# A stream of 30 expert blocks: the second batch's results stored plainly and gathered by token

## What was changed

Both batches' results are stored in block order by SyncE and gathered by token by GpSimd; the second batch's gathers stand behind the last block's store. The blocks of both batches are one loop of 30, without a drain between. The second batch's projections are spread over pieces 2 to 13 (they were in 2 to 9), its sort starts at piece 18 (13) and is woven in in smaller portions, and its normalisation moves from VectorE to GpSimd, ahead of the scatter. The tiles of the first batch are summed in blocks 18, 20, 22 and 24, those of the second after the last block.

```diff
 QA = 0
-QS = QA + 13
+PREP = tuple(QA + 2 + (3 * i + 1) // 2 for i in range(NCHUNK // 4))
+QS = PREP[-1] + 5
...
-        ORDER = (0, 1, 2, 4, 5, 6, 7, 3)
+        ORDER = tuple(range(NT))
         TURN = {u: r for r, u in enumerate(ORDER)}
-        SUM_AT = {NBK + 7: 0, NBK + 10: 1, NBK + 12: 2}
-        did, didf = [sb(f"did{b}", [P, CH], U32) for b in range(RD)], sb("didf", [P, CH])
...
-              (xs[0][:, :, :], xs[1][:, :, :], h0[:, 0:2, :], xT_sb[:, 0:2, :], h0[:, 2:4, :], xs[0][:, :, :],
-               xs[1][:, :, :], h0[:, 0:2, :])]
+              (xs[0][:, :, :], xs[1][:, :, :], h0[:, 0:2, :], h0[:, 2:4, :])] * 2
...
             def store_y(n):
 
+                b, j = divmod(n, NBK)
                 sp_.wait_ge(s_ysb, n + 1)
-                sp_.dma_start(ys_d[0].rearrange("(n p c) q -> n p c q", p=P, c=CH)[n, :, :, :], ysb[n % RY]).then_inc(s_yst[n % RY], 16)
-
-            def back(u):
-
-                b, i = divmod(u, NT // NB)
-                for n in range(NB * NBK - RY, NB * NBK):
-                    sp_.wait_ge(*kept(n))
-                if u >= 5:
-                    sp_.wait_ge(s_ln["ln4"][0].sem, s_ln["ln4"][0].per * TURN[u - 5] + 2)
-                sp_.dma_start(yl[u], ys_d[b][0:2 * T, :].rearrange("(s p c) q -> p s c q", s=2, p=P)
-                              [:, :, CH * i:CH * (i + 1), :]).then_inc(s_yl[u - 4], 16)
+                sp_.dma_start(ys_d[b].rearrange("(n p c) q -> n p c q", p=P, c=CH)[j, :, :, :], ysb[n % RY]).then_inc(s_yst[n % RY], 16)
 
             def store(u):
                 r = TURN[u]
                 sp_.wait_ge(s_norm["ln4"], r + 1)
                 sp_.dma_start(out[:, CH * u:CH * (u + 1), :], o_sb[r % 4]).then_inc(s_out[r % 4], 16)
...
-            for b in range(NB):
-                last = NBK * (b + 1)
-                for n in range(NBK * b, last):
-                    if n % NBK == 0:
-                        load_x(n)
-                        load_x(n + 1)
-                    e = load_up(n)
-                    if n + 2 < last:
-                        load_x(n + 2)
-                    if 3 <= n < NBK + 3:
-                        store_y(n - 3)
-                    load_down(n, e)
-                    if n - 4 in SUM_AT and n < last - 1:
-                        store(SUM_AT[n - 4])
-            store(1)
-            store(2)
+            load_x(0)
+            load_x(1)
+            last = NB * NBK
+            for n in range(last):
+                e = load_up(n)
+                if n + 2 < last and (n + 2) // NBK == n // NBK:
+                    load_x(n + 2)
+                if n >= 3 and n != NBK + 2:
+                    store_y(n - 3)
+                load_down(n, e)
+                if n + 2 < last and (n + 2) // NBK != n // NBK:
+                    load_x(n + 2)
+                if n == NBK + 1:
+                    store_y(NBK - 1)
+                if n - 4 in SUM_AT:
+                    store(SUM_AT[n - 4])
+            for n in range(last - 3, last):
+                store_y(n)
             for u in range(NT // NB, NT):
-                back(u)
-            for u in ORDER[3:]:
                 store(u)
...
-            def experts(b):
-                first, last = NBK * FT * b, NBK * FT * (b + 1)
-                turn_x(NBK * b)
-                turn_x(NBK * b + 1)
-                up(first)
-                up(first + 1)
-                for q in range(first, last):
+            def experts():
+                last = NB * NBK * FT
+                turn_x(0)
+                turn_x(1)
+                up(0)
+                up(1)
+                for q in range(last):
                     n, f = divmod(q, FT)
                     if q + LAG < last:
                         up(q + LAG)
-                    if f == 1 and n + 2 < NBK * (b + 1):
+                    if f == 1 and n + 2 < NB * NBK:
                         turn_x(n + 2)
                     if q == QA:
                         attention(1, ps[7], 0)
                     if q == QA + 1:
                         attention(1, ps[7], 1)
-                    if QA + 2 <= q < QA + 2 + TC // 2:
-                        half(TC // 2 + q - QA - 2, ps[7], 1)
+                    if q in PREP:
+                        half(TC // 2 + PREP.index(q), ps[7], 1)
                     down(q)
-                    if f == 2 and n > NBK * b:
+                    if f == 2 and n > 0:
                         turn_y(n - 1)
-                    if q == QS + 3:
+                    if q == QS + 5:
                         ranks(1, ps[7])
-                turn_y(NBK * (b + 1) - 1)
+                turn_y(NB * NBK - 1)
...
-            def norm3(g):
-
-                b, i = divmod(g, TC // 2)
-                dve.wait_ge(s_ln3r, 4 * (g + 1))
-                for k in range(2):
-                    at = slice(2 * g + k, 2 * g + k + 1)
-                    ins = V.tensor_scalar(x3[b][:, 2 * i + k, 0:P], xp[:, g % 4, k, 0:P], rstd3[:, at], shift3[:, at],
-                                          ALU.mult, ALU.add)
-                ins.then_inc(s_ln3n, 1)
-                yield
...
             def finish(u):
...
-                dve.wait_ge((s_yget if b == 0 else s_yl)[u % 4], 16 * 2 * CH if b == 0 else 16)
+                dve.wait_ge(s_yget[u % 4], 16 * 2 * CH * (b + 1))
...
-                    if QA + 3 <= q < QA + 3 + TC // 2:
-                        weave(stats3(TC // 2 + q - QA - 3))
-                    if QA + 5 <= q < QA + 5 + TC // 2:
-                        weave(logits3(TC // 2 + q - QA - 5))
-                        weave(norm3(TC // 2 + q - QA - 5))
-                    advance(sort, {0: 7, 1: 6, 2: 4, 3: 6, 5: 7, 6: 7, 7: 5, 8: 5}.get(q - QS, 0))
+                    if q - 1 in PREP:
+                        weave(stats3(TC // 2 + PREP.index(q - 1)))
+                    advance(sort, {0: 7, 1: 6, 3: 4, 4: 6, 6: 4, 7: 4, 8: 4, 9: 4, 10: 4, 11: 4}.get(q - QS, 0))
                     if n in SUM_AT:
                         if f == 0:
...
+                if b == 1:
+                    pool.wait_ge(s_ln3r, 4 * (g + 1))
+                    L.tensor_tensor(lg[:, 2 * i:2 * i + 2, :], xp[:, g % 4, :, P:P + NE],
+                                    rstd3[:, at].unsqueeze(2).to_broadcast([P, 2, NE]), ALU.mult).then_inc(s_lg, 1)
+                    for k in range(2):
+                        c = slice(2 * g + k, 2 * g + k + 1)
+                        ins = L.tensor_scalar(x3[b][:, 2 * i + k, 0:P], xp[:, g % 4, k, 0:P], rstd3[:, c], shift3[:, c],
+                                              ALU.mult, ALU.add)
...
-            def put_y(n):
-
-                b = n // NBK
-                pool.wait_ge(s_ysb, n + 1)
-                pool.wait_ge(s_did, n + 1 - NBK)
-                for c in range(CH):
-                    L.indirect_dma_start(ys_d[b][:, :], bass.IndirectOffsetOnAxis(ap=did[n % RD][:, c:c + 1], axis=0),
-                                         ysb[n % RY][:, c, :], None).then_inc(s_ysc[n % RY], 16)
-
-            def get_y(lo, hi):
+            def get_y(b, lo, hi):
 
                 if lo == 0:
-                    for n in range(NBK - RY, NBK):
+                    for n in range((b + 1) * NBK - RY, (b + 1) * NBK):
                         pool.wait_ge(*kept(n))
-                    pool.wait_ge(s_pev, TC)
                 for i in range(lo, hi):
                     u, at = divmod(i, 2 * CH)
                     k, c = divmod(at, CH)
+                    if b == 1 and at == 0:
+                        pool.wait_ge(s_ln["ln4"][0].sem, s_ln["ln4"][0].per * u + 2)
                     at = CH * u + c
-                    L.indirect_dma_start(yl[u][:, k, c, :], None, ys_d[0],
-                                         bass.IndirectOffsetOnAxis(ap=pos[0][:, k, at:at + 1], axis=0)
+                    L.indirect_dma_start(yl[u][:, k, c, :], None, ys_d[b],
+                                         bass.IndirectOffsetOnAxis(ap=pos[b][:, k, at:at + 1], axis=0)
                                          ).then_inc(s_yget[u], 16)
 
             def experts():
-                for n in range(NB * NBK):
-                    for g in range(TC // 2):
-                        if (QA + 4 + g) // FT == n:
-                            norm3(TC // 2 + g)
-                    if n >= NBK + 1:
-                        put_y(n - 1)
-                    if 3 <= n - NBK < 11:
-                        get_y(3 * (n - NBK - 3), 3 * (n - NBK - 2))
-                    if 5 <= n < 13:
-                        scatter(1, 4 * (n - 5), 4 * (n - 4))
-                    if n in SUM_AT:
-                        ln_pool(pool, "ln4", TURN[SUM_AT[n]])
-                put_y(NB * NBK - 1)
-                get_y(24, 32)
-                for u in ORDER[3:]:
-                    ln_pool(pool, "ln4", TURN[u])
+                for g in range(TC // 2):
+                    norm3(TC // 2 + g)
+                scatter(1, 0, 2 * TC)
+                get_y(0, 0, 3 * 2 * CH)
+                ln_pool(pool, "ln4", 0)
```

(74 more changed lines are left out.)

## What the kernel has to compute

```python
x = layernorm(x + L0_attn(x))      # state-space mixer
x = layernorm(x + L0_ffn(x))       # gated adapters, top 2 of 8
x = layernorm(x + L1_attn(x))      # q k^T v without softmax
x = layernorm(x + L1_ffn(x))       # mixture of experts, below

def L1_ffn(x, router_w, w1, b1, w2, b2):             # 8 experts, 128 -> 512 -> 128
    probs = softmax(x @ router_w.T)
    wt, idx = top_k(probs, 2)
    wt = wt / (wt.sum(-1, keepdims=True) + 1e-9)
    out = 0
    for e in range(8):
        w_e = where(idx == e, wt, 0).sum(-1)
        out += w_e[:, None] * (relu(x @ w1[e].T + b1[e]) @ w2[e].T + b2[e])
    return out
```

## Where the time went without the edit

| | us |
|---|---|
| median of three runs (lowest, highest) | 662.0 (661.87, 662.85) |
| profiled execution's own time | 662.99 |
| its span | 661.3 |
| TensorE busy | 503.0 (76%) |
| VectorE busy | 420.8 (64%) |
| ScalarE busy | 371.3 (56%) |
| GpSimd busy | 323.9 (49%) |
| share of the chain that ended last: TensorE, GpSimd, VectorE | 41%, 21%, 14% |
| L1842, indirect stores of the second batch's results, 44 + 16 | 43.9 + 16.6 |

### Profiler output for the unedited kernel

How to read it: one execution, slowest core, us unless ns; L and a number is a source line. 1 busy time by engine, 2 the same in 40 slices (tenths; PEclk the granted TensorE clock), 3 DMA queues, 4 the chain that set the end, 5 groups by cost and what they waited for, 6 DMA issues and landing times.

```text
span 661.3 us, 8906 instructions
## 1 busy us (share of the span) xinstructions
PE 503.0 (76%) x2551; PEld 398.4 (60%) x2551; DVE 420.8 (64%) x1202; ACT 371.3 (56%) x736; POOL 323.9 (49%) x410
## 2 busy tenths in 40 slices
PE   3665889898989898784765896899968996886500
PEld 1644667686868687563644674688747885664300
DVE  3929789887887886677221388766654664564333
ACT  3255565848484845550311475598965984765404
POOL 0233743536353535553873061377000677777774
PEclk9677799989898987796756798999998997897855
DMA  7033506151415050400112555499736785664252
GB/s 241 24 121 99 202 15 210 28 192 46 155 33 185 18 201 9 145 1 16 46 47 87 177 160 161 145 290 304 237 128 223 245 252 164 183 203 138 72 171 80
DMA packets 31904, 90.16 MB, mean 136 GB/s; under 512 B 6752, under 2 KB 7232, under 8 KB 30480
## 3 DMA queue, kind: packets, MB, share of 16 engines
q1 hardware_dynamic: 26864, 79.23, 36.9%
q0 software_dynamic: 4992, 10.36, 4.7%
HBM read 65.82 MB, written 30.82 MB: 146 GB/s over the span
## 4 chain that ended last, share of the span: by engine, by line
PE 41%; POOL 21%; DVE 14%; issue 14%; ACT 7%; DMA 2%; SPq 0%; DVEq 0%; POOLq 0%; ACTq 0%
POOL y_back L1842 9%; PE ps L933 5%; PE ps L415 4%; PE ps L417 3%; PE ps L416 3%; DVE acc L1381 3%; PE ps L839 3%; ACT x L598 2%; POOL xs L1855 2%; PE ps L871 2%; PE ps L1058 2%; POOL rstdln L590 2%; PE ps L860 2%; PE ps L1055 2%; PE ps L857 2%
## 5 line engine op out<-in xcount | busy, mean ns | idle before, releaser
L1833 POOL DMA_INDIRECT x_sorted<-x,pos x64 | 62.9, 983 | 51.8 <-DVE le L70 24.6
L1842 POOL DMA_INDIRECT y_back<-z,did x44 | 43.9, 999 | 64.5 <-DVE z L1601 51.8
L1640 DVE TENSOR_TENSOR x_lo<-acc,x_hi 128x512 fp32r<-128x512 f32 x60 | 41.2, 686 | 41.9 <-ACT x_hi L1287 41.9
L598 ACT ACTIVATE x<-x,shiftln,rstdln 128x128 f32<-128x128 f32 x80 | 32.8, 483 | 56.6 <-POOL shiftln L592 56.6
L1381 DVE SCALAR_TENSOR_TENSOR acc<-raw,convw_sb,acc 128x512 f32<-128x512 f32 x72 | 57.5, 801 | 6.5 <-ACT raw L1151 5.2
L415 PE MATMUL ps<-wst,stage 128*128 128x512 f32 x120 | 52.2, 435 | 0.0
L417 PE MATMUL ps<-wst,stage 128*128 128x512 f32 x120 | 49.5, 412 | 0.0
L416 PE MATMUL ps<-wst,stage 128*128 128x512 f32 x120 | 49.3, 411 | 0.0
L933 PE MATMUL ps<-Wu_sb,h 128*128 128x128 f32 x256 | 42.8, 318 | 4.9 <-DVE h L1495 4.9
L933 PEld LDWEIGHTS ps<-Wu_sb,h 128*128 128x128 f32 x256 | 37.4, 222 | 9.6 <-DVE h L1495 6.4
L1287 ACT ACTIVATE x_hi<-ps,bsel 128x512 fp32r<-128x512 f32 x60 | 42.4, 707 | 0.0
(11 more groups left out here) (279 smaller groups left out, 1535.4 us busy)
## 6 DMA issues: line engine op xcount, KB each, us to landing
stage<-w_split SPq DMA_DIRECT2D x60, 512.0 KB, 4.9
w_split<-wst SPq DMA_DIRECT2D x8, 1024.0 KB, 10.2
xg<-x_sorted SPq DMA_DIRECT2D x30, 264.0 KB, 3.3
x_sorted<-in_pad SPq DMA_DIRECT2D x6, 1056.0 KB, 8.7
rows<-decay_rows SPq DMA_DIRECT2D x8, 512.0 KB, 4.9
y_back<-z SPq DMA_DIRECT2D x9, 256.0 KB, 3.2
wraw<-in_w1T SPq DMA_DIRECT2D x8, 256.0 KB, 9.0
wraw<-in_w2T SPq DMA_DIRECT2D x8, 256.0 KB, 9.5
```

The source lines that it names most:

```text
L598: ins = nc.scalar.activation(x[:, c, :], x[:, c, :], ACT.Identity, scale=stats[k][t % len(stats[k])][2][:, c:c + 1], bias=shift[k][t % len ...
L1640: V.tensor_tensor(h1_lo[i], h1[i], h1_hi[i].bitcast(F32), ALU.subtract).then_inc(s_hlo, 1)
L1833: L.indirect_dma_start(xs_d[b][:, :], bass.IndirectOffsetOnAxis(ap=pos[b][:, k, c:c + 1], axis=0), x3[b][:, c, :], None).then_inc(s_scat, 16)
L1842: L.indirect_dma_start(ys_d[b][:, :], bass.IndirectOffsetOnAxis(ap=did[n % RD][:, c:c + 1], axis=0), ysb[n % RY][:, c, :], None).then_inc( ...
```

## Expected

It took GpSimd's queue (60 indirect stores, 32 gathers) to bound the second batch. Blocks to 582.8, less 7, plus 3: 578.8; 6 more: 585; 45 more: 630; landing to end: 644.3, so about 645 us, between 635 and 656.

## Measured

Slower: a run takes 1.2% more time than it did.

The changed kernel takes 669.5 us (median of four runs, 668.7 to 672.4), the kernel before 662.1 us beside it (four runs, 661.9 to 662.9): ratio 1.0117, 95% interval 1.0086 to 1.0148. It is slower by 7.3 us. The forecast was 645 us.

What follows compares the result with a forecast made beforehand.

Steps and rivals of the forecast that it cites:

- a tail of 65.5 us: After the last block's products at 578.8 us: 6 us to the store's landing, 45 us gathers, then the end at 644.3.
- 32 gathers and two normalisations: Behind the last block's landed result, wholly exposed: gathers of 1.29 us, two normalisations of 1.9 us, 45 us, to 630.
- the landing behind them: After the last gather's instruction, its data was to land in 2 us, an estimate.
- 15 blocks of 6.47 us: Second batch on TensorE: from block 14's products at 485.7 us, undisturbed blocks bring the last to 582.8.
- 7 us for the spread routing work: First batch, fifth to eleventh input: six steps took 53.1 us, 38.8 undisturbed; half counted as won, 7 us.
- 3 us for the first batch's tiles: Blocks 18 to 24: the four first-batch tiles woven in may cost 3 us again, products then at 578.8.
- The strongest way to the other side: Four blocks carrying a tile's sums or waiting for gathers take 11.9 us each: 22 us more, 667 us; slower had 0.05.
- Block 15 follows block 14 at once: At the joint of the batches: the drain and refill at 485.7 us vanish.

## Looking back

### Why the prediction was wrong

The forecast was 645 us. It had the last block's products end at 578.8 us and a tail of 65.5 us behind them. The products ended at 605.4 and the tail took 62.1. So the tail was sized well: 32 gathers and two normalisations were forecast at 45 us and took 45.3, from 610.5 to 655.8; the landing behind them, put at 2 us by an estimate without a row, took 1.6. The step that failed is the stream. The forecast let 15 blocks of 6.47 us follow block 14 without a stop, to 582.8 us, took off 7 us for the spread routing work and added 3 us for the first batch's tiles. Against this the products came 26.6 us late: 3.8 us because input 0 came later, 10.4 and 4.4 us in two stops at the joint of the batches, 6.5 us more than the 3 us in the blocks with the tiles, and 1.5 us in smaller pieces.

**The main cause of the slower time.** The 32 gathers behind the last block are exposed. With plain loads of the same bytes in their place, which leaves out the gathering by token, the way from the last result to the end fell from 61.3 to 28.6 us and the time to 632.9 us, beside 664.0 for the kernel before. In the kernel before that way was 39.5 us, so the change pays 21.9 us more there. It was to be repaid by an earlier last result; that came 15.6 us earlier (606.2 instead of 621.9), not some 42 as the forecast had it. The missing part was lost in the stream, and the largest single stop of it is enough to decide the sign: with 8 of the second batch's 32 scatters left out, the kernel took 656.7 us beside 664.0 (ratio 0.9884, 0.9798 to 0.9969), faster than before, with the tail as long as in the change (61.3 us).

Point by point:

- *Input 0 came 3.8 us later* (364.9 instead of 361.1). No code ahead of it is changed. Over eight profiled executions that share this code it came at 361.1 to 362.0 us in the four whose granted clock from 100 to 150 us was 0.97, the kernel before among them, and at 363.3 to 365.8 in the four where it was 0.90, the changed kernel among them. I don't count this as the change's; why the clock differs wasn't settled.
- *The routing work spread over more pieces gives back 7 us.* Right: input 0 to 14 took 102.8 instead of 109.4 us.
- *Block 15 follows block 14 at once.* Wrong, 10.4 us. The sort moved to a later piece and the scatter with it: its first instruction came 68.6 us behind input 0 (62.4 before), its last data at 475.8 us, when input 15 was due at about 474. Before, the scatter's last instruction ended at 464.4 us (474.5 in the change), and the drain of TensorE put off input 15 to 488.2. I had sized the scatter's removal from TensorE's way and not asked when it ends. SyncE waited 9.5 us for it at the head of its queue, and block 14's weights stood behind: TensorE waited 4.4 us for the rows and 1.9 for the weights, and most of the rest went at a granted clock of 0.50, which held for the next 9.3 us. With 8 scatters fewer the two steps took 12.9 instead of 23.4 us. With block 14's up weights (those of the first layer) ahead in the queue, and block 17's ahead of a store, they took 19.9. The joint as such does not stop TensorE: with the one loop of 30 blocks put into the kernel before, whose routing work stays where it was, the two steps took 12.9 us as well, and inputs 0 to 14 took 110.0. What the spread of the routing work gave, the late scatter took back.
- *Nothing was allowed for the joint's second stop*, 4.4 us between inputs 18 and 19: block 17's weights stood in SyncE's queue behind the store of block 14, which waited for its result until 501.6 us, and TensorE waited 2.6 us for them. With the weights ahead of the store the step took 6.46 instead of 10.86 us.
- *The first batch's tiles cost 3 us in blocks 18 to 24.* Mis-sized: from input 20, which is turned in block 18, to input 29 it was 67.7 us, 9.5 more than nine steps of 6.47. Four of these steps took 7.5 to 7.6 us, which makes 4.4, and one took 11.6. In that one ScalarE waited 2.4 us, and TensorE behind it 2.6, for GpSimd's normalisation, which stands behind 24 gathers, and from 540 to 548 us the granted clock was 0.79. With the normalisation after 16 gathers, and the weights ahead as well, the wait was 4.5 us at the next tile: it had moved and not gone away.

With all three stops attacked together (SyncE's order and the place of the normalisation changed, 8 scatters left out) the kernel took 655.6 us beside 662.8 (ratio 0.9857, 0.9774 to 0.9939), and the way from input 0 fell from 302.6 to 292.1 us, not to the 284 that I expected of it. From input 20 to 29 it still took 70.0 us, where the forecast had 61.2. A wait of 3.2 us for the normalisation behind the gathers is part of that. Whether the blocks would run at the forecast's pace without any gathers beside them was not tried.

The strongest way to the other side named 667 us, close to the result, by another mechanism: four blocks of 11.9 us, as long as two of the first batch's blocks, which in fact carried the sort of the second batch. Of the steps that carry a tile only one was that long (11.6). The number was luck.

The joint by itself is worth little: the kernel before with one loop of 30 blocks and its old indirect stores took 659.6 us beside 664.0 (ratio 0.9965, 0.9920 to 1.0009), not told apart. Its way from input 0 was 4.4 us shorter: GpSimd's queue of stores and gathers, which sets its end, began 7 us sooner and took 131.2 us instead of 128.6.

The Trainium skill, page "Perfetto Trace Analysis", section "DMA Instruction — SWDGE (GPSIMD)", says that such an instruction's recorded end is the end of making descriptors and not of the transfer. The trace agrees: the last gather's record ends at 655.78 us and VectorE, waiting for its data, starts at 657.36.

### What to carry to other kernels

Work moved behind the last block costs its full length; price what must be won elsewhere, and then ask of each thing that the moved stream needs when it ends, not how long it takes. Where a drain is removed, list what it was hiding: here the scatter had ended 24 us before its first rows were turned, and an earlier need and a later scatter together used that up. In a queue that runs in order, a load that waits for a slow producer holds all that stands behind it, so put what is needed next and is ready ahead of it.

### What the hardware showed that was not expected

The stop at the joint of the batches, 4.7 us from 474.0 us on with 0.30 us of TensorE work, was followed by 9.3 us at a granted clock of 0.50, the level of 1.2 GHz, ahead of it 1.00; there matmuls of 512 columns started 0.42 to 0.43 us apart (483.54, 483.96, 484.39) instead of 0.23 to 0.24 (468.80, 469.03, 469.27, 469.50). The Trainium skill, page "TensorE: Matmul & The Clock Gate", section "Wait — 56ns, not 53.3ns?", gives 426.7 ns and 215.7 ns from start to start for this at the two levels; the trace agrees with the first and is some 17 ns above the second. A gap in a stream thus cost more than its length: 6.3 us of waits, 10.4 us of loss.

An indirect DMA of 128 rows holds GpSimd for about 1.25 us from start to start, whether it stores (513.34, 514.60, 515.87 in the kernel before) or gathers (613.16, 614.41, 615.65 in the change). The data of the last 32 gathers came in block order by four plain transfers, all issued from 603.23 to 605.15 us in the run that had them; between one and the other lie the 32.7 us of the tail.
